# Reordering the short stretches of a two-layer transformer kernel, with four hidden buffers in the experts

**Profile.** The page is one execution under the profiler, slowest core; times in us unless marked ns, Lnnn a source line. Parts: engine busy times, 40 slices in busy tenths (PEclk is TensorE's granted clock), DMA queues, the critical chain, the costliest instruction groups (busy, mean ns, idle before and its releaser), DMA issues. The chain is left out here.

```text
span 741.2 us, 18742 instructions
## 1 busy us (share of the span) xinstructions
PE 636.3 (86%) x6069; PEld 546.0 (74%) x6069; DVE 639.0 (86%) x1937; ACT 550.7 (74%) x1479; POOL 500.2 (67%) x595
## 2 busy tenths in 40 slices
PE   2644699999999999997577999999999999974697
PEld 1423688999998899996456888888888888852365
DVE  4988799999999999997597999999999999958677
ACT  5960598999998998898336878888888888873532
POOL 2673478878877877878337777777777777754323
PEclk9755999999999999999868999999999999995899
DMA  8501001111111111111020000000000000000000
GB/s 315 156 0 37 16 22 38 30 31 37 31 31 37 30 31 37 32 30 38 1 15 9 8 9 8 8 10 8 9 9 9 8 13 12 9 2 29 0 30 30
DMA packets 36480, 22.55 MB, mean 30 GB/s; under 512 B 10912, under 2 KB 34592, under 8 KB 36128
## 3 DMA queue, kind: packets, MB, share of 16 engines
q1 hardware_dynamic: 36384, 21.35, 10.0%
HBM read 20.29 MB, written 1.05 MB: 29 GB/s over the span
## 5 line engine op out<-in xcount | busy, mean ns | idle before, releaser
L1658 DVE SCALAR_TENSOR_TENSOR rope_b<-ps,w_xkv,const 64x256 f32<-64x256 f32 x256 | 123.8, 483 | 8.2
L1756 POOL TENSOR_TENSOR qkT<-rope_a,qkT 128x512 f16<-128x512 f32 x64 | 74.1, 1157 | 55.2 <-ACT qkT L1576 55.2
L1467 PE MATMUL ps<-hT,w_fqkv 128*128 128x256 f16 x768 | 98.2, 280 | 2.8 <-DVE hT L246 1.5
L1749 POOL TENSOR_TENSOR rope_a<-rope_a,rope_b 128x512 f32<-128x512 f32 x64 | 81.7, 1276 | 13.6 <-DVE rope_b L1658 13.6
L1467 PEld LDWEIGHTS ps<-hT,w_fqkv 128*128 128x128 f16 x768 | 76.9, 100 | 13.4 <-DVE hT L246 1.9
L1200 DVE CUSTOM_DVE_ANT_0 prob<-ps,mask,small 128x192 f32<-128x192 f32 (+1 forms) x128 | 56.7, 481 | 16.0 <-issue 14.4
L939 PE MATMUL ps<-probT,vpair 128*128 128x128 f16 (+1 forms) x768 | 63.6, 232 | 4.4 <-DVE oT L1219 4.4
L1053 ACT ACTIVATE prob<-prob,neg_max 128x192 f32<-128x192 f32 (+1 forms) x128 | 64.0, 501 | 3.3 <-DVE neg_max L1200 3.3
L1330 POOL TENSOR_TENSOR rope_b<-rope_b,qk_raw 128x512 f32<-128x512 f32 x32 | 40.6, 1270 | 35.2 <-DVE qk_raw L1175 35.2
L1583 ACT ACTIVATE prob<-prob,neg_max 128x128 f32<-128x128 f32 (+1 forms) x128 | 56.7, 444 | 9.1 <-DVE neg_max L1669 8.9
L1654 DVE SCALAR_TENSOR_TENSOR rope_a<-ps,w_xkv,const 128x256 f32<-128x256 f32 x128 | 61.3, 479 | 1.7 <-PE ps L1467 1.6
(11 more groups left out here) (227 smaller groups left out, 1836.2 us busy)
## 6 DMA issues: line engine op xcount, KB each, us to landing
w_fo<-in_L_xattn_wq SPq DMA_DIRECT2D x2, 1024.0 KB, 10.4
w_fo<-in_L_xattn_wo SPq DMA_DIRECT2D x2, 1024.0 KB, 5.5
piece<-in_L_ffn_wq SPq DMA_DIRECT2D x16, 128.0 KB, 2.2
piece<-in_L_ffn_wk SPq DMA_DIRECT2D x16, 128.0 KB, 2.2
piece<-in_L_ffn_wv SPq DMA_DIRECT2D x16, 128.0 KB, 2.2
piece<-in_L_ffn_wo SPq DMA_DIRECT2D x16, 128.0 KB, 2.1
piece<-in_L_ffn_we SPq DMA_DIRECT2D x32, 64.0 KB, 1.9
x<-in_x SPq DMA_DIRECT2D x2, 512.0 KB, 6.8
```

Of the source, the lines that this page charges most:

```text
L1467: last = nc.tensor.matmul(bank(j % 2, 256 * i, 256 * i + 256), m.w_fqkv[:, w, c, i, bass.ds(h * HD, HD)], hT[:, a, c, bass.ds(b * S, S)], ...
L1658: nc.vector.scalar_tensor_tensor(out=rope_b[to, j % 2, cols], in0=bank(j % 2)[of, cols], scalar=bias[of, i, h:h + 1], in1=sinT[of], op0=AL ...
L1749: nc.gpsimd.tensor_tensor(rope_a[:, j % 2], rope_a[:, j % 2], rope_b[:, j % 2], ALU.add).then_inc(s["rope"], 1)
L1756: nc.gpsimd.tensor_tensor(m.qkT[:, j % 2, 1], rope_a[:, j % 2], m.qkT[:, j % 2, 0], ALU.subtract).then_inc(s["qlo"], 1)
```

**Timings so far.**

| | us |
|---|---|
| median of 3 runs | 743.46 (742.29 to 744.82) |
| the profiled execution | 742.95 |
| its span | 741.2 |

**Task.**

```python
x = x + _L0_xattn_ref(_layernorm(x), ctx, ctx)          # attention to 64 context rows
x = x + _L0_ffn_ref(_layernorm(x), weight, norm_weight) # rms norm, 8-bit activations, ternary weight
x = x + _L1_xattn_ref(_layernorm(x), ctx, ...)          # 16 heads of 128, context and causal
x = x + _L1_ffn_ref(_layernorm(x), ...)                 # the block below

def _L1_ffn_ref(hidden_states, ...):
    a = _attention(_layernorm(hidden_states, ln1_w, ln1_b), wq, bq, wk, bk, wv, bv, wo, bo)
    h = hidden_states + a
    m = _moe(_layernorm(h, ln2_w, ln2_b), w_gate, we1, be1, we2, be2)
    return h + m

def _moe(h, w_gate, we1, be1, we2, be2):                # E = 4 experts, inner width 256, top 2
    raw = softmax(x @ w_gate)
    top_vals, top_idx = top_k(raw, 2)
    w = softmax(top_vals)
    comb = zeros((t, E)).at[arange(t)[:, None], top_idx].add(w)
    hmid = gelu(einsum('td,edi->tei', x, we1) + be1)
    eout = einsum('tei,eid->ted', hmid, we2) + be2
    return einsum('te,ted->td', comb, eout)
```

**Modification.**

- Ternary weight: its three rounding steps on VectorE go from the end of `layer0_attention` into two waits of `layer0_ffn`; its transposes and copy go behind the norm.
- Weight splits of GpSimd: those of the first feed-forward are placed after the normalization, the last three go to the start of `layer1_ctx_attention`, behind its normalization.
- Second attention: the 8 residual steps (`inner_stream`) go ahead of the first rope, the second half of the low parts (`ln_lo`) goes behind the first row maximum, and the bias add over 8 tiles becomes four adds of 2 tiles inside the head loop. The sum of the two streams for tiles 0 to 5 is also made in the head loop, and the experts' part adds only the last 2.
- Experts: four hidden buffers for two, up projections run four units ahead, the exponentials of the routing come before the gelu table, the ranking is made in 5 wide steps and one fused one in place of 15, bias rows of unit u + 4 are added right after unit u, and the last down projection goes to the banks of the up projections.

```diff
@@ layer0_attention, vector
             dve.wait_ge(wprep, 2)
-            nc.vector.tensor_scalar(wrow, wrow, winv, -1.0, ALU.mult, ALU.max).then_inc(wprep, 1)
-            dve.wait_ge(wprep, 3)
-            nc.vector.tensor_scalar(wrow, wrow, 1.0, MAGIC, ALU.min, ALU.add).then_inc(wprep, 1)
-            dve.wait_ge(wprep, 4)
-            nc.vector.tensor_scalar(wrow, wrow, MAGIC, None, ALU.subtract).then_inc(wprep, 1)
@@ layer0_ffn, gpsimd
                 nc.gpsimd.tensor_tensor(rms[:, cols], rms[:, cols], m.neg_half[:, cols], ALU.pow).then_inc(scaled, 1)
-            split_lo(*m.split_later[0], (3,))
-            split_lo(*m.split_later[1], range(4))
-            split_lo(*m.split_later[2], range(4))
+                if g == 0:
+                    split_lo(*m.split_later[0], (3,))
+            pool.wait_ge(ln["xn"], NT)
+            split_lo(*m.split_later[1], (0, 1, 2))
+            pool.wait_ge(quanted, 2)
+            split_lo(*m.split_later[1], (3,))
+            split_lo(*m.split_later[2], (0,))
@@ layer0_ffn, vector
             nc.vector.tensor_reduce(xabs, xabs4, AX.X, ALU.max).then_inc(xabsed, 1)
+            nc.vector.tensor_scalar(wrow, wrow, winv, -1.0, ALU.mult, ALU.max).then_inc(wprep, 1)
             dve.wait_ge(xmax_turned, 1)
             nc.vector.tensor_reduce(xmax1, xmax_row, AX.X, ALU.max).then_inc(xmaxed, 1)
+            dve.wait_ge(wprep, 1)
+            nc.vector.tensor_scalar(wrow, wrow, 1.0, MAGIC, ALU.min, ALU.add).then_inc(wprep, 1)
+            dve.wait_ge(wprep, 2)
+            nc.vector.tensor_scalar(wrow, wrow, MAGIC, None, ALU.subtract).then_inc(wprep, 1)
...
@@ layer1_ctx_attention, gpsimd
             m.ln_rstd(pool, ln, tiles)
+            pool.wait_ge(ln["xn"], NT)
+            _i, src, dst = m.split_later[2]
+            for k in (1, 2, 3):
+                cols = slice(512 * k, 512 * k + 512)
+                nc.gpsimd.tensor_tensor(dst[:, 1, cols], src[:, cols], dst[:, 0, cols],
+                                        ALU.subtract).then_inc(s_wo_rest, 1)
             nc.gpsimd.memset(m.mask[:], 0.0).then_inc(s_mask, 1)
@@ layer1_attention, tensor
-            pe.wait_ge(ln["lo"], 4)
             score(0, 0)
             project(0, 3)
             v_project(0, 1, 1)
+            pe.wait_ge(ln["lo"], 4)
             slots(0, True, False)
@@ layer1_attention, vector
-            m.ln_lo(dve, ln, 4, 2, ln_gain, ln_shift)
-            dve.wait_ge(ln["rstd"], 2)
+            m.ln_lo(dve, ln, 4, (0,), ln_gain, ln_shift)
             dve.wait_ge(s_bias, 32)
             nc.vector.tensor_scalar(bias, bias, WS, None, ALU.mult).then_inc(s_wsbias, 1)
             dve.wait_ge(s_wsbias, 1)
+            dve.wait_ge(ln["rstd"], 2)
+            for T in tiles:
+                inner_stream(T)
             rope(0, 0, 0)
             rope(0, 0, 1)
-            inner_stream(0)
             rope(0, 1, 0)
             rope(0, 1, 1)
-            inner_stream(4)
             rope(0, 2, 0)
-            rope(0, 2, 1)
             dve.wait_ge(s_mask, 3)
             row_max(0, 0)
+            rope(0, 2, 1)
             row_inv(0, 0)
+            m.ln_lo(dve, ln, 4, (1,), ln_gain, ln_shift)
@@ layer1_attention, gpsimd, slots
+                    if j == 3 and n < B:
+                        add_out_bias(n)
                     if not (last and j >= 1):
                         rope_sum(n + (j + 3) // 4, (j + 3) % 4)
+                    if j == 3 and n >= G and n % G == 0:
+                        join_streams(n // G - 1)
...
-            nc.gpsimd.tensor_tensor(h_[:], h_[:], out_bias.unsqueeze(1).broadcast_to([P, NT, D]), ALU.add).then_inc(s["x"], 1)
+            pool.sem_inc(s["x"], 1)
@@ layer1_moe, gpsimd
-            nc.gpsimd.tensor_tensor(x[:], x[:], m.h[:], ALU.add).then_inc(s_ready, 1)
+            nc.gpsimd.memset(earlier, 0.0).then_inc(s_order, 1)
+            pool.wait_ge(s_order, 1)
+            for i in range(1, E):
+                nc.gpsimd.memset(earlier[:, i, 0:i], 1.0).then_inc(s_order, 1)
+            pool.wait_ge(s_route, 2)
+            rows = slice(NT - 2, NT)
+            nc.gpsimd.tensor_tensor(x[:, rows], x[:, rows], m.h[:, rows], ALU.add).then_inc(s_ready, 1)
@@ layer1_moe, tensor
+            for u in range(1, AHEAD):
+                expert_up(u)
             for u in range(2 * E):
-                if u + 1 < 2 * E:
-                    expert_up(u + 1)
                 expert_down(u)
+                if u + AHEAD < 2 * E:
+                    expert_up(u + AHEAD)
@@ layer1_moe, scalar
-            nc.scalar.preload_act_table(ACT.Gelu)
...
-            hidden(0)
             act.wait_ge(s_route, 2)
             nc.scalar.activation(raw, logit, ACT.Exp, scale=1.0 / WS).then_inc(s_exp, 1)
-            act.wait_ge(s_route, 8)
+            act.wait_ge(s_route, 7)
             nc.scalar.activation(comb, tmp, ACT.Exp).then_inc(s_exp, 1)
-            for u in range(1, 2 * E):
+            nc.scalar.preload_act_table(ACT.Gelu)
+            for u in range(2 * E):
                 hidden(u)
@@ layer1_moe, vector
+            mine = raw.unsqueeze(3).broadcast_to([P, NT, E, E])
+            rival = raw.unsqueeze(2).broadcast_to([P, NT, E, E])
+            step(nc.vector.tensor_tensor(ties, rival, mine, ALU.is_equal))
+            dve.wait_ge(s_order, E)
+            step(nc.vector.tensor_tensor(ties, ties, earlier.unsqueeze(1).broadcast_to([P, NT, E, E]), ALU.mult))
+            step(nc.vector.tensor_tensor(beats, rival, mine, ALU.is_gt))
+            step(nc.vector.tensor_tensor(beats, beats, ties, ALU.add))
+            step(nc.vector.tensor_reduce(rank, beats, AX.X, ALU.add))
...
+            for u in range(E):
+                bias_rows(u)
+                expert_rows(u)
+                bias_rows(u + E)
+            for u in range(E, 2 * E):
+                expert_rows(u)
```

More of the change, by code:

```diff
@@ L232, in ln_lo @@
     def ln_lo(dve, ln, first_bank, groups, scale=None, shift=None):
-        for g in range(groups):
+        for g in range(groups) if isinstance(groups, int) else groups:
             dve.wait_ge(ln["xT"], 4 * g + 4)
@@ L641, in layer0_ffn @@
     wrow = m.prob[:, 0].rearrange("p (o i) -> p o i", o=2)
-    wscale = m.fcols[:, 49:50]
+    wscale, winv = m.fcols[:, 49:50], m.fcols[:, 50:51]
+    wprep = sem("f0_wprep")
     wT = m.scratch[:, 7168:7680].rearrange("p (c o) -> p c o", c=C)
@@ L729, in _ @@
             ones = m.ws_row[:, 0:P]
+            m.ln_turn(pe, ln, tiles, 0)
+            pe.wait_ge(xabsed, 1)
+            nc.tensor.transpose(xmax_row, xabs, m.ident).then_inc(xmax_turned, 1)
+            pe.wait_ge(xmaxed, 1)
+            nc.tensor.matmul(xmax_all, ones[0:1], xmax1, start=True, stop=True).then_inc(xall, 1)
+            pe.wait_ge(wprep, 3)
             for o in range(2):
@@ L734, in _ @@
             last.then_inc(w_turned, 1)
[L735 to L739, removed]
             pe.wait_ge(w_ready, 1)
@@ L754, in _ @@
             nc.scalar.activation(dst4[:, 0], src4, ACT.Copy).then_inc(s_hi, 1)
-            act.wait_ge(w_turned, 1)
-            nc.scalar.activation(wT.rearrange("p c o -> p (c o)"), bank(4), ACT.Copy).then_inc(w_ready, 1)
             _i5, src5, dst5 = m.split_later[2]
@@ L765, in _ @@
                                      scale=gamma[:, c:c + 1]).then_inc(gained, 1)
+            act.wait_ge(w_turned, 1)
+            nc.scalar.activation(wT.rearrange("p c o -> p (c o)"), bank(4), ACT.Copy).then_inc(w_ready, 1)
 def layer1_ctx_attention(nc, m):
@@ L803, in layer1_ctx_attention @@
     squares = [m.h[:].rearrange("p t d -> p (t d)")[:, 512 * i:512 * i + 512] for i in range(2)]
-    s_stats = sem("x1_stats_next")
+    s_stats, s_wo_rest = sem("x1_stats_next"), sem("x1_wo_rest")
     s_nw, s_tab, s_pre, s_turned = sem("x1_nw"), sem("x1_tab"), sem("x1_pre"), sem("x1_turned_tables")
@@ L945, in out_project @@
                 h, k = (n % G) * G + j, 4 * n + j
+                if k == 8:
+                    pe.wait_ge(s_wo_rest, 3)
                 pe.wait_ge(s["olo"], k + 1)
@@ L1415, in layer1_attention @@
     s_mask = sem("f1_mask")
+    s_hb = sem("f1_hb")
     s_vec, s_bias, s_ob, s_wsbias = sem("f1_vec"), sem("f1_bias"), sem("f1_ob"), sem("f1_wsbias")
@@ L1697, in slots, with inner_stream @@
                     out_lo(n, j)
[L1699 to L1703, removed]
+            def inner_stream(T):
+                nc.vector.tensor_scalar(h_[:, T, :], x[:, T, :], m.meanvar[:, T, 0:1], m.rstd[:, T:T + 1],
+                                        ALU.subtract, ALU.mult).then_inc(s_h, 1)
             m.ln_stats(dve, ln, tiles, known=EARLY)
@@ L1757, in qk_lo, with add_out_bias @@
                                         ALU.subtract).then_inc(s["qlo"], 1)
+            def add_out_bias(b):
+                pool.wait_ge(s_h, 2 * b + 2)
+                nc.gpsimd.tensor_tensor(h_[:, 2 * b:2 * b + 2], h_[:, 2 * b:2 * b + 2],
+                                        out_bias.unsqueeze(1).broadcast_to([P, 2, D]), ALU.add).then_inc(s_hb, 1)
```

(77 more changed lines are left out.)

**Estimate beforehand.** TensorE and VectorE together were taken to bound the two head loops, a chain of small steps the stretches between. Terms of -3, +1.5, -3.8 and -8 us sum to -13.3 us, giving 730.2 us, range 725.5 to 735.5.

**Outcome.** The edit saved 1.6% of the run time.

| | before | changed | ratio, 95% interval |
|---|---|---|---|
| median, us | 743.88 (742.29 to 744.82, 4 runs) | 732.06 (730.26 to 732.82, 4 runs) | 0.984 (0.9814 to 0.9866) |
| a second set | 742.94 (9 runs) | 731.39 (730.14 to 733.25, 5 runs) | 0.9846 (0.9824 to 0.9868) |
| span of the profiled execution, us | 741.2 | 730.8 | |

The account below looks back on a forecast made before the run.

Parts of the forecast that it names:

- First feed-forward: First feed-forward and the part before: weight splits wait until after the norm, ternary steps move into waits; together -3 us.
- Context attention: Start of context attention: three splits delay GpSimd's first root about 1 us and VectorE's table steps collide with it; +1.5 us.
- Second attention: Start of second attention: first slot freed of low parts and stretched residual steps, -2.8 us, and of the bias add; -3.8 us.
- The adds moved into the loop find slack on GpSimd: Second attention's head loop: GpSimd was claimed to have slack for the moved adds; no separate size given.
- Experts: Experts' part: faster norm and filled TensorE idle time, less a loss to hoisted bias steps; together -8 us.
- The norm: Experts' norm: 3.35 us against 6.87 us, beside the 4.69 us add that is gone; -3.5 us.
- Filling TensorE's 5.54 us gap: Experts, before the second down projection: up projections fill TensorE's idle time and the stretched projection; worth 7 us.
- The hoisted bias steps: Experts' first four units: eight bias steps each stop while GpSimd works, VectorE becomes the limit; gives back 2.5 us.
- The rival named: Second head loop: seven adds delay rope sums, 2 us each, experts' VectorE loses 6 us; about 748 us; slower: chance 0.02.

**Why the prediction was right on the total and wrong on the second attention.**

**The main cause of the measured outcome** is the experts' part: it went from 67.1 to 58.6 us, 8.5 of the 10.4 us between the two profiled spans. With that part alone put back as before, the kernel took 740.12 us; the changed one takes 732.06 us. 730.2 us was predicted, in 725.5 to 735.5.

**First feed-forward, -3 us predicted: right.** Normalizing steps of VectorE stretched beside GpSimd were to be freed. They fell from 6.04 to 2.83 us, and the part and the end of the one before gained 3.6 us. Of the 0.6 us more than forecast, 0.5 us is the floor: 3.35 us was taken for it, from the context attention's norm with GpSimd said to be idle. GpSimd was not idle there, it wrote the mask beside that norm, and three of the eight steps took 0.55 to 0.62 us instead of 0.40; without it the same norm takes 2.83 us too. This part was not run by itself. The Trainium skill, "SBUF — State Buffer", "Who interferes with whom", says that VectorE and GpSimd share a port pair which one holds for a whole instruction, and that tensor_scalar in its two-port mode takes it. The trace agrees: away from such work a step took 0.40 to 0.43 us, and 1.10 to 1.24 us beside GpSimd's 1.15 us splits. In the experts' norm before the change it was a single step of the eight that waited: it took 4.59 us beside the 4.69 us add.

**Context attention, +1.5 us predicted: the direction was right, the mechanism missed its larger half, 2.1 us measured.** Three weight splits ahead of GpSimd's first root were to delay it and to stall VectorE's table steps. That is 0.5 us (first key rope 3.1 us early where the norm was 3.6 us early). The other 1.5 us go with TensorE's clock. Window rows of the kernel before, the gap ahead of the second key projection and the work after it:

```profile
77.20:79.90 2.70, 0.03 (x1) 0.00 (x0) 2.22 (x10) 0.60 (x1) 1.02 (x2) 1.00 0.30 74
79.90:82.50 2.60, 2.56 (x32) 2.30 (x32) 2.00 (x5) 0.97 (x4) 2.10 (x3) 1.00 0.07 24
```

and of the changed kernel:

```profile
74.00:76.80 2.80, 0.00 (x0) 0.00 (x0) 2.32 (x11) 0.00 (x0) 1.14 (x2) 0.99 0.32 75
76.80:79.50 2.70, 2.64 (x22) 2.47 (x23) 1.70 (x3) 0.50 (x2) 2.15 (x3) 0.50 0.05 20
```

TensorE was idle for 2.71 us before and for 4.12 us after the change; the first was followed by the 2.4 GHz level, the second by 1.2 GHz, at which 22 matmuls took as long as 32. Of the 1.4 us that the gap grew, only 0.5 us is lateness behind it; for the rest TensorE had finished the work ahead of it sooner. In all seven profiled executions that have the changed code here the second key projection starts 14.7 us after the norm's start, the clock then falls, and the first score comes 8.6 to 9.3 us after the first key rope; in the kernel before, at full clock, 7.6 us. No run held the clock and changed the rest, so the clock's share is read from these rows and not isolated.

**Second attention, -3.8 us predicted: this step failed; -0.4 us measured.** Its first half held in size: with the second half of the low parts moved behind and the 4.52 us add gone from the start, the second head came 4.2 us earlier against the part's start. How that divides is open: the mean granted clock on the way there was 0.77 before (379.44 to 398.56 us) and 0.94 after (377.14 to 392.83 us), and the add's place was taken by a wait of 4.67 us for the load of the output bias, which now started later; neither was in the forecast. The failing sentence is "The adds moved into the loop find slack on GpSimd". They did not. GpSimd is busy for only 78% of that loop (178.62 of 230 us before), but in a slot with a weight split its round of rope sum, wait for ScalarE's high part, low part and split takes 4.5 us against a pace of 4.24 us. Only the fourth slot of a group has slack. An add of 1.27 us ahead of the rope sum uses it up: heads of the third to fifth group took 4.4 to 4.5 us. Without the add GpSimd's round through that slot was short, 3.13 us from rope sum to rope sum; with it, it was 4.36 us, and the four rounds of a group took 17.8 us, where a group of the kernel before takes 17.1. With the same adds placed behind the rope sum, and the bias load started earlier, these heads took 4.24 to 4.36 us, the loop kept its whole lead to the 62nd head (6.5 us and not 3.3) and the kernel took 727.14 us. The sums of the two streams, which did stand behind the rope sum, cost nothing that shows: the stretch from the 21st to the 62nd head, in which all three lie, took 174.9 to 175.0 us in four executions with them and 174.9 us in two without. So it is the place on the round that counts, and a busy share didn't show it. The last 1.4 us of the loss are not GpSimd's: in the last group, where TensorE had 2.0 us of idle time, its clock fell to half in this execution. What decides that is open. It fell there in four of the eight profiled executions (the changed kernel twice, the one with the old experts, the one with the bias steps in their own units) and not in the other four, among them the kernel before.

**Experts, -8 us predicted: right in size, -8.5 us.** The norm was to give 3.5 us; it fell from 6.87 to 2.69 us, and with the 4.69 us stream add put back beside it, and the sums in the head loop taken out, the part took 3.1 us more, the kernel 733.99 us. Filling TensorE's 5.54 us gap and the stretched second down projection was to give 7 us: with two buffers for four the part took 2.7 us more (734.0 us), so the run-ahead alone is worth that; the rest of this term, shorter routing (12.4 to 5.0 us from its first step to its last) with the exponentials ahead of the gelu table, was not run by itself. The hoisted bias steps were to give 2.5 us back: with them back in their own units the kernel took 728.89 us for 731.39 beside it, 2.5 us less (2.4 us in the stretch of the units). One detail was wrong. I put the 4.88 us of the second down projection down to waits for bias steps. The window row of the kernel before says clock:

```profile
702.80:706.00 3.20, 3.20 (x16) 2.28 (x17) 3.20 (x9) 0.00 (x0) 0.00 (x0) 0.50 0.02 5
```

TensorE, idle for 5.54 us, came back at 1.2 GHz: 16 matmuls in 3.20 us. Filling the gap paid twice, once for the gap and once for the clock.

**Why the bias steps stall.** In the changed kernel four of them took 1.67 us with GpSimd idle, and eight took 6.49 us where it made low parts for much of the time. A product step, which reads one operand from PSUM, took 0.48 us alone and 0.48 us in the midst of GpSimd's low parts:

```profile
685.98 1.67 DVE L2051 SCALAR_TENSOR_TENSOR x<-w_fqkv,x 128x256 f32<-128x256 f32 x4
...
687.20 8.87 POOL L1910 TENSOR_TENSOR w_fqkv<-w_fqkv 128x1024 f16<-128x1024 f32 x4 [4.50 <-ACT w_fqkv L1983]
...
692.13 0.48 DVE L2061 SCALAR_TENSOR_TENSOR x<-ps,w_fqkv,x 128x256 f32<-128x256 f32 x1 [4.48 <-PE ps L1939]
```

The Trainium skill, "SBUF — State Buffer", "Who interferes with whom", says that a VectorE instruction with two inputs in SBUF contends with a GpSimd instruction that reads SBUF, and that one with at most one such input, outside the two-port modes, does not. The trace agrees with both.

**The sum.** The misses partly cancelled: the second attention gave 3.4 us less than forecast, the feed-forward and the experts 1.1 us more, and the context attention cost 0.6 us more. So a good part of the small distance to the measured time is luck. The rival named, a slower kernel by 2 us lost for each of seven adds, had the mechanism right for the four bias adds but not the size, about 0.7 us each for three of them. Its 748 us doesn't add up from its own terms either: 730.2 + 14 + 6 is 750.2.

**What to carry to other kernels.**

Before work is moved to an engine with "slack", follow that engine's own round through one pass of the loop, its waits for others included: here a 78% busy GpSimd had a round of 4.5 us against a pace of 4.24. If work must go in, put it where the engine waits for another one's answer, not ahead of the result that others wait for. VectorE work with both operands in SBUF is cheap only where GpSimd is idle, so hoisting it into a busy stretch can cost more than the wait it was to save.

**What the runs showed of the hardware that was not expected.**

- TensorE's clock after a gap is part of the gap's price. After 2.71 us idle the clock stayed at 2.4 GHz; after 4.12, 4.95 and 5.54 us it came back at 1.2 GHz, and the work behind it took 1.5 to 2.3 us longer. After 3.64 to 4.05 us, at the same place as the 4.12 us but in four other runs, it came back at 2.4 GHz and fell to 1.2 GHz 0.4 to 1.3 us into the work.
- It isn't fixed by the code. The last group of heads, with idle times of about 2.0 us, ran at a mean of 0.59 in one execution of the changed kernel and at 1.00 in the run with two hidden buffers, which has the same instructions up to there. That moves a part's end by 1.0 to 1.4 us, as much as some of the effects under study. For such effects the length of the altered part is a better measure than the kernel's end, and the stretch from its first altered step is better still: 0.7 us of the 3.1 us by which the experts' part was shorter with each unit's bias steps in place came from the clock ahead of the altered steps.
